# A change to the second attention of an eight-core kernel: 512-column probabilities, tokens weighed before the value projection, row maxima sent by DMA, and a new order of steps

## The chip, the cores and the metric

The kernel runs on the 8 cores of one Trainium2 chip. Each core takes 4 of the 32 images and shares nothing with the others. The metric is the device time of the slowest core in microseconds; the figure of a kernel is the median of its runs. A core has five engines that work side by side: TensorE (PE, with its weight loads as PEld), VectorE (DVE), ScalarE (ACT), GpSimd (POOL) and SyncE (SP, here only a queue for transfers).

## What is computed

One core's 4 images are 1024 tokens of 64 channels each. They go through a windowed attention and an MLP, a gated layer with a layer norm, a first full attention, a mixture of 32 experts over the top 8 tokens, a second full attention, and a router that mixes 2 of 8 experts. The change is in the second attention:

```python
def _L3_attn_ref(x, Wq, bq, Wk, bk, Wv, bv):
    TEMP = (2 * 64) ** 0.5
    q = jnp.einsum('bnf,of->bno', x, Wq) + bq
    k = jnp.einsum('bnf,of->bno', x, Wk) + bk
    v = jnp.einsum('bnf,of->bno', x, Wv) + bv
    scores = jnp.einsum('bnf,bmf->bnm', q, k) / TEMP
    alpha = jax.nn.softmax(scores, axis=-1)
    return jnp.einsum('bnm,bmf->bnf', alpha, v)
...
t = t + _L3_attn_ref(_ln_t(t), ...)
```

## The kernel before

**Stages and the order.** The program has the stages `setup`, `blocks` (windowed attention, MLP, gated layer), `attend` (first attention), `pool` (experts over top tokens), `qkv` (second attention, lines 1595 to 1904) and `route`. Each engine walks a list of its own, a text in `ORDER` (line 2177), whose words are a stage, a step, an image and a part: `qkv: score 1 3` is the step `score` of image 1, part 3. An engine does its steps in that order and no other; semaphores hold it where an input is late. So a step that waits also holds everything behind it on its engine.

**The second attention.** The work of an image is cut into 8 tiles of 128 queries. Values that need more than 16 bits go as a high and a low half in f16. For image n:

- `norm` normalises the tokens (POOL: `norm_rstd` line 104, `norm_apply` line 111, `cut_low` line 125), turns them (line 139) and takes them (line 150). `proj` (line 1805) makes q and k in 4 pieces of 512 columns and v in two pieces, 16 small matmuls (lines 1824, 1825). ACT takes the high halves (lines 1732, 1734, 1736), DVE the low ones (lines 1675, 1678, 1683, and 1681 for the last key tile's v, which stays f32).
- `range g` (line 1849): two matmuls of 512 columns give rough scores of query tile g. DVE takes the negative row maximum (line 1705).
- `row g`: PE turns the 128 maxima into a row (line 1859), DVE copies it (line 1709) into row 64 of `a_qm`, where it is subtracted by the score matmuls.
- `score g` (lines 1876, 1878): 16 matmuls of 128 columns, keys on the partitions. ACT takes the exponential of 128x1024 (line 1754) and rounds 7 of the 8 key tiles to f16 (line 1759, 896 columns). POOL makes their low halves (`cut`, line 1778, 896 columns).
- `weigh g`: the probabilities are the stationary operand, v moves with 66 columns: one f32 matmul for the last key tile (line 1891) and 21 in f16 (lines 1895 to 1897).
- `final p`: for every pair of tiles DVE inverts the two sums (line 1715) and adds the result to the tokens (line 1719, twice).

`pr`, `prh` and `prl` have 4 buffers, the score banks 2, and the weighed sums one bank, `ps_o`, so a pair's first `weigh` waits for the `final` before it. After the last `final` come `totals` (line 1575) and all `mix` steps of `route`.

## Time and profile before

| What | us |
|---|---|
| median of 3 runs | 403.42 (401.67 to 403.83) |
| time of the profiled execution | 400.28 |
| its span on the slowest core (core 2) | 398.5 |
| spans of the 8 cores | 395.1 to 398.5 |
| TensorE, VectorE, ScalarE, GpSimd busy | 309.2, 305.2, 283.9, 243.3 |
| second attention: first exponential to last `final` | 264.45 to 359.8 |
| first to last low half on GpSimd | 266.5 to 357.9 |

An engine's busy time is the union of its instructions. A row names the source line (L12 is line 12), the engine, the operation, its output and inputs by the program's names, and their shapes; "idle before" is how long the engine had nothing to do and what ended that.

### The profile page before, as it was taken

What the parts mean: (1) busy time and instruction counts of PE and PEld (TensorE: products, weight loads), DVE (VectorE), ACT (ScalarE), POOL (GpSimd) and SP (SyncE); (2) the same over time, 40 slices, a digit from 0 to 9 for tenths busy, and PEclk for the clock granted to TensorE, in tenths of its full rate; (3) what the DMA queues carried; (4) which work ended last, traced back from release to release, by engine and by line L of the source; (5) the groups of instructions that cost most, each with busy time, mean ns of one, the idle gap of its engine ahead of it and who ended that gap; (6) DMA issues with size and microseconds to landing.
All of it is one profiled execution on the core that took longest, in us unless ns stands there. A gap on an engine that the chain in (4) does not pass through costs nothing.

```text
span 398.5 us, 10398 instructions; the slowest of 8 cores (395.1 to 398.5 us)
## 1 busy us (share of the span) xinstructions
PE 309.2 (78%) x4296; PEld 221.1 (55%) x4296; DVE 305.2 (77%) x572; ACT 283.9 (71%) x479; POOL 243.3 (61%) x189
## 2 busy tenths in 40 slices
PE   0479698696784677899999965679979999987561
PEld 0346455464652545586866953248877878883210
DVE  6698758767768466767768786998888888778896
ACT  1446468959567287979789743538878897978995
POOL 7634345053776759648670183313579989998774
PEclk9999869889897589999999995879999999999997
DMA  7613340211010030201010100001000000000001
GB/s 167 142 40 87 70 112 24 58 54 50 7 56 2 0 81 2 79 3 26 2 28 2 30 15 0 13 15 28 16 2 15 3 16 3 2 4 0 30 26 53
DMA packets 8265, 13.57 MB, mean 34 GB/s; under 512 B 2420, under 2 KB 3769, under 8 KB 8218
## 3 DMA queue, kind: packets, MB, share of 16 engines
q1 hardware_dynamic: 6188, 8.15, 8.4%
q10 hardware_dynamic: 2030, 4.76, 4.4%
q8 instruction: 34, 0.56, 0.6%
q14 instruction: 13, 0.11, 0.1%
HBM read 6.74 MB, written 1.05 MB: 20 GB/s over the span
## 4 chain that ended last, share of the span: by engine, by line
PE 41%; DVE 20%; ACT 15%; POOL 8%; issue 5%; DMA 5%; SPq 3%; ACTq 0%; DVEq 0%
ACT f_mixed_s L2109 6%; PE banks L1172 4%; PE banks L1876 3%; PE banks L1878 3%; POOL work_rstd L104 3%; PE banks L1849 3%; DMA staged<-in_experts_dram 2%; POOL work_hl L125 2%; PE banks L139 2%; DVE bl_gll L582 2%; SPq L486 2%; DVE a_nmax L1705 2%; PE banks L896 2%; PE banks L1158 2%; DVE held L85 2%
## 5 line engine op out<-in xcount | busy, mean ns | idle before, releaser
L104 POOL TENSOR_TENSOR work_rstd<-work_ss,nhalf 128x8 f32<-128x8 f32 x28 | 50.2, 1792 | 58.2 <-DVE work_ss L98 58.1
L1778 POOL TENSOR_TENSOR a_prl<-a_pr,a_prh 128x896 f16<-128x896 f32 x32 | 60.2, 1898 | 27.1 <-ACT a_prh L1759 27.1
L1705 DVE TENSOR_REDUCE a_nmax<-banks 128x1 f16<-128x1024 f32 x32 | 39.2, 1224 | 5.1 <-PE banks L1849 4.0
L1754 ACT ACTIVATE a_pr<-banks 128x1024 f32<-128x1024 f32 x32 | 32.3, 1020 | 9.2 <-PE banks L1878 8.4
L1102 ACT ACTIVATE a_ex<-banks,shift 128x1024 f32<-128x1024 f32 x32 | 34.7, 1106 | 5.2 <-PE banks L1159 5.1
L1876 PE MATMUL banks<-a_qx,a_kh 128*128 128x128 f16 x256 | 32.0, 222 | 0.3 <-DVE a_qm L1709 0.3
L92 ACT ACTIVATE work_sq<-held 128x512 f32<-128x512 f32 x28 | 17.6, 628 | 20.4 <-DVE held L85 9.9
L1878 PE MATMUL banks<-a_qm,a_kl 128*128 128x128 f16 x256 | 32.0, 222 | 0.0
L125 POOL TENSOR_TENSOR work_hl<-work_xn,work_hl 128x504 f16<-128x504 f32 (+1 forms) x18 | 21.7, 1204 | 16.7 <-ACT work_hl L117 16.7
L1759 ACT ACTIVATE a_prh<-a_pr 128x896 f16<-128x896 f32 x32 | 29.6, 949 | 0.4
L1067 DVE TENSOR_TENSOR a_exl<-a_ex,a_exh 128x1024 f16<-128x1024 f32 x20 | 25.3, 1286 | 3.5 <-ACT a_exh L1109 3.4
L150 DVE COPY work_xT<-banks 128x1024 f16<-128x1024 f16 x24 | 16.4, 688 | 15.0 <-PE banks L139 14.9
L139 PE MATMUL banks<-half_consts,work_hl 128*128 128x128 f16 x224 | 20.1, 242 | 10.1 <-POOL work_hl L125 7.4
L1876 PEld LDWEIGHTS banks<-a_qx,a_kh 128*128 128x128 f16 x256 | 25.3, 99 | 2.7 <-DVE a_qm L1709 1.8
L2109 ACT ACTIVATE f_mixed_s<-banks,f_gates 128x64 f32<-128x64 f32 x112 | 26.6, 498 | 0.0
L1878 PEld LDWEIGHTS banks<-a_qm,a_kl 128*128 128x128 f16 x256 | 25.4, 99 | 1.2 <-issue 0.3
L1158 PE MATMUL banks<-work_xT 128*128 128x512 f16 x64 | 24.3, 380 | 1.1 <-ACT a_ex L1102 0.9
L139 PEld LDWEIGHTS banks<-half_consts,work_hl 128*128 128x128 f16 x224 | 15.7, 109 | 15.6 <-issue 9.0
L1159 PE MATMUL banks<-work_xT,a_xTb 128*128 128x512 f16 x64 | 24.3, 379 | 0.0
L111 POOL TENSOR_TENSOR work_xn<-held,work_rstd 128x512 f32<-128x512 f32 x22 | 23.4, 1064 | 1.3
L1172 PE MATMUL banks<-xn,a_ex 128*128 128x65 f32 x192 | 23.9, 275 | 0.1
L1896 PE MATMUL banks<-a_vl,a_prh 128*128 128x66 f16 x224 | 23.9, 192 | 0.0
(281 smaller groups left out, 1155.0 us busy)
## 6 DMA issues: line engine op xcount, KB each, us to landing
staged<-in_experts_dram ACTq DMA_DIRECT2D x8, 256.0 KB, 3.8
staged<-in_experts_dram ACTq DMA_DIRECT2D x4, 512.0 KB, 3.6
tokens<-in_x_dram SPq DMA_DIRECT2D x4, 256.0 KB, 6.9
bl_km<-qk_high SPq DMA_DIRECT2D x32, 32.0 KB, 2.0
a_xTb<-work_xT SPq DMA_DIRECT2D x8, 128.0 KB, 2.4
out_dram<-tokens SPq DMA_DIRECT2D x4, 256.0 KB, 2.2
bl_qg<-qk_high SPq DMA_DIRECT2D x12, 64.0 KB, 2.0
bl_km<-qk_low SPq DMA_DIRECT2D x16, 32.0 KB, 2.0
```

The costliest lines, as they stand in the source:

```text
L104: nc.gpsimd.tensor_tensor(w["rstd"], w["ss"], nhalf, ALU.pow).then_inc(ln["rstd"], 1)
L125: engine.tensor_tensor(w["hl"][:, :, low:low + n], x[:, :, 0:n], w["hl"][:, :, high:high + n], ALU.subtract).then_inc(ln["pair"], 1)
L139: last = nc.tensor.transpose(bank[:, g * P:(g + 1) * P], w["hl"][:, g, 0:2 * C], ident16)
L1102: nc.scalar.activation(exps(at), ps_s[:, m % 2], ACT.Exp, bias=shift[:]).then_inc(exped, 1)
L1158: nc.tensor.matmul(out, wk[ha]["xT"][:, tok], z, start=True, stop=False)
L1172: return nc.tensor.matmul(outs[ha][:, g], e[:, P * g:P * g + P], xn1[ha][:, m], start=m == 0 and g in FRESH[ha], stop=False, skip_group_ch ...
L1705: nc.vector.tensor_reduce(nmax[:, g, C:C + 1], ps_a, AX.X, ALU.max, negate=True).then_inc(maxed, 1)
L1754: nc.scalar.activation(pr[:, g % RING], ps_s[:, g % 2], ACT.Exp).then_inc(exped, 1)
L1778: nc.gpsimd.tensor_tensor(prl[:, r], pr[:, r, 0:P * SPLIT], prh[:, r], ALU.subtract).then_inc(low, 1)
L1876: nc.tensor.matmul(out, kh[h][:, keys], qx[h][:, queries], start=True, stop=False, skip_group_check=True)
L1878: last = nc.tensor.matmul(out, kl[h][:, keys], qm[h][:, queries], start=False, stop=True, skip_group_check=True)
L2109: ins = nc.scalar.activation(mixed_s[:, h, e, g // 2], ps_e[:, g % BANKS, C * e:C * e + C], ACT.Identity, scale=gates[q][h][:, g, e:e + 1] ...
```

## The change

**The value projection moves behind the weighing.** The attention weighs the normalised tokens `hl` themselves (high and low half as the stationary operand, 128 columns, and the high half alone for the low probabilities), with the probabilities as the moving operand of 512 columns. DVE copies the bank of sums (`take`), and four f32 matmuls of 66 columns (`turn`) multiply by the value weights `net.value`, which `setup` prepares once. The v pieces of `proj` and their ACT and DVE steps go. `final` now comes once in half an image, with 4 tiles.

**The unit is a half of 512 queries.** A score chunk is 2 key tiles by 512 queries: 4 matmuls of 512 columns in place of 16 of 128. A half has 4 chunks. All 8 key tiles now go as f16 pairs, so the `cut` of ACT and of POOL takes 1024 columns.

**Row maxima go by transfers.** The step `row` leaves PE and DVE; SP sends each tile's 128 maxima (one f16 on each of 128 partitions) into row 64 of `a_qm`. The first chunk of a half waits for 4 of them.

**Buffers and memsets.** Each image has work buffers of its own, so waits on a buffer's earlier user go. `constants` has 4 memsets of 128x1024 in place of 13 of several sizes. A dead branch of the first attention goes. All lists in `ORDER` are laid anew; of that diff a few lines stand here.

```diff
+            if j == 3:
+                at = COLS["v3"].start - c.start
+                dve.wait_ge(net.idents_loaded, 16)
+                nc.vector.tensor_copy(net.value[:, C + 1:C + 2], net.ident[:, C - 1:C])
+                nc.vector.tensor_scalar(net.value[:, 0:C + 1], fed_bank(j)[:, at:at + C + 1], IWS, None, ALU.mult)
...
+        def row(n, g):
+            if g % GROUP == 0:
+                if n or g:
+                    sp.wait_ge(rowed, 16 * (count(n, g) - 1))
+                if n >= 2:
+                    sp.wait_ge(scored, NT * (n - 1))
+                else:
+                    sp.wait_ge(set_up, 1)
+            sp.wait_ge(maxed, count(n, g))
+            sp.dma_start(qm[n % 2][C:C + 1, P * g:P * g + P], nmax[n % 2][:, g:g + 1]).then_inc(rowed, 16)
+
+        return {"copy": copy, "row": row}
...
-        def final(n, p):
-            h = n % 2
-
-            dve.wait_ge(weighed, count(n, 2 * p + 1))
+            nc.vector.tensor_reduce(nmax[n % 2][:, g:g + 1], ps_a, AX.X, ALU.max, negate=True).then_inc(maxed, 1)
+
+        def take(n, half):
+
+            if n:
+                dve.wait_ge(turned, half_count(n - 1, half))
+            dve.wait_ge(weighed, count(n, GROUP * half + GROUP - 1))
+            nc.vector.tensor_copy(sums[half][:], ps_o).then_inc(taken, 1)
+
+        def final(n, half):
+            dve.wait_ge(turned, half_count(n, half))
             nc.vector.reciprocal(rinv[:], outs[:, :, ONE]).then_inc(inverted, 1)
-            dve.wait_ge(inverted, pair_count(n, p))
-            for k in range(2):
-                tile = res[n][:, 2 * p + k, 0:V]
-                ins = nc.vector.scalar_tensor_tensor(tile, outs[:, k, 0:V], rinv[:, k:k + 1], tile, ALU.mult, ALU.add)
+            dve.wait_ge(inverted, half_count(n, half))
+            for r in range(GROUP):
+                tile = res[n][:, GROUP * half + r, 0:V]
...
-        def cut(n, g):
-            h = n % 2
-            r = g % RING
-            pool.wait_ge(high, count(n, g))
-            nc.gpsimd.tensor_tensor(prl[:, r], pr[:, r, 0:P * SPLIT], prh[:, r], ALU.subtract).then_inc(low, 1)
+        def cut(n, c):
+            r = c % RING
+            pool.wait_ge(high, count(n, c))
+            nc.gpsimd.tensor_tensor(prl[:, r], pr[:, r], prh[:, r], ALU.subtract).then_inc(low, 1)
...
             for h in range(2):
-                nc.gpsimd.memset(vh[h][:, :, ONE:ONE + 1], 1.0)
...
-                nc.gpsimd.memset(qm[h][C:P, :], 0.0)
-                ins = nc.gpsimd.memset(kl[h][C:P, :], 0.0)
...
+                nc.gpsimd.memset(qm[h][:], 0.0)
+                ins = nc.gpsimd.memset(kl[h][:], 1.0)
             ins.then_inc(set_up, 1)
 
...
+        def score(n, c):
+            h, half = n % 2, c // GROUP
+            if c % GROUP == 0:
+                if c == 0:
+                    pe.wait_ge(set_up, 1)
+                    pe.wait_ge(proj_low, PROJ)
+                    pe.wait_ge(copied[h], 32 * (n // 2) + 32)
+                pe.wait_ge(rowed, 16 * GROUP * half_count(n, half))
+            if past(n, c, 2):
+                pe.wait_ge(exped, count(n, c, 2))
+            queries = half_of(half)
+            for a in range(2):
+                j = 2 * (c % GROUP) + a
+                keys, out = slice(P * j, P * j + P), ps_s[:, c % 2, 512 * a:512 * a + 512]
+                nc.tensor.matmul(out, kh[h][:, keys], qx[h][:, queries], start=True, stop=False)
+                last = nc.tensor.matmul(out, kl[h][:, keys], qm[h][:, queries], start=False, stop=True)
+            last.then_inc(scored, 1)
+
+        def weigh(n, c):
+            h, r, half = n % 2, c % RING, c // GROUP
+            if c % GROUP == 0 and (n or half):
+                pe.wait_ge(added, half_count(n, half) - 1)
+            pe.wait_ge(low, count(n, c))
+            for a in range(2):
+                j, of = 2 * (c % GROUP) + a, slice(512 * a, 512 * a + 512)
+                nc.tensor.matmul(ps_o, wk[n]["hl"][:, j, 0:2 * C], prh[:, r, of], start=(j == 0), stop=False,
                                  skip_group_check=True)
-                last = nc.tensor.matmul(out, kl[h][:, keys], qm[h][:, queries], start=False, stop=True,
-                                        skip_group_check=True)
-            last.then_inc(scored, 1)
...
-            for j in range(SPLIT, NT):
-                nc.tensor.matmul(out, pr[:, g % RING, P * j:P * j + P], vf[h][:, j - SPLIT], start=(j == SPLIT),
-                                 stop=False, skip_group_check=True)
-            for j in range(SPLIT):
-                high_j, low_j = (s[:, g % RING, P * j:P * j + P] for s in (prh, prl))
-                nc.tensor.matmul(out, high_j, vh[h][:, j], start=False, stop=False, skip_group_check=True)
-                nc.tensor.matmul(out, high_j, vl[h][:, j], start=False, stop=False, skip_group_check=True)
-                last = nc.tensor.matmul(out, low_j, vh[h][:, j], start=False, stop=(j == SPLIT - 1),
-                                        skip_group_check=True)
+                last = nc.tensor.matmul(ps_o[0:C], wk[n]["hl"][:, j, 0:C], prl[:, r, of], start=False,
+                                        stop=(j == NT - 1), skip_group_check=True)
             last.then_inc(weighed, 1)
 
-        return {"norm": norm, "proj": project, "range": rank, "row": turn_max, "score": score,
-                "weigh": weigh}
+        def turn_back(n, half):
+            pe.wait_ge(taken, half_count(n, half))
+            for r in range(GROUP):
+                last = nc.tensor.matmul(outs[:, r], sums[half][:, P * r:P * r + P], net.value[:], start=True, stop=True)
+            last.then_inc(turned, 1)
+
+        return {"norm": norm, "proj": project, "range": rank, "score": score, "weigh": weigh, "turn": turn_back}
...
@@ -2530,51 +2469,54 @@
...
+        qkv: row 0 7
         pool: mask_cut 1
-        qkv: copy 2 0, copy 2 1, copy 3 0, copy 3 1
+        qkv: row 1 0, row 1 1, row 1 2, row 1 3, row 1 4, row 1 5, row 1 6, copy 2 0, row 1 7, copy 2 1, row 2 0
+        qkv: row 2 1, row 2 2, row 2 3, row 2 4, row 2 5, row 2 6, row 2 7, row 3 0, copy 3 0, copy 3 1, row 3 1
```

On GpSimd, in the second attention after the first image's 8 low halves (`a_prl`), these rows stand before the change; `work_rstd`, `work_xn` and `work_hl` are steps of a norm:

```order
L1778 TENSOR_TENSOR a_prl<-a_pr,a_prh 128x896 x8
L104 TENSOR_TENSOR work_rstd<-work_ss,nhalf 128x8
L111 TENSOR_TENSOR work_xn<-held,work_rstd 128x512
L125 TENSOR_TENSOR work_hl<-work_xn,work_hl 128x8x63
L1778 TENSOR_TENSOR a_prl<-a_pr,a_prh 128x896 x2
L104 TENSOR_TENSOR work_rstd<-work_ss,nhalf 128x8
L1778 TENSOR_TENSOR a_prl<-a_pr,a_prh 128x896
L111 TENSOR_TENSOR work_xn<-held,work_rstd 128x512
L1778 TENSOR_TENSOR a_prl<-a_pr,a_prh 128x896 x5
L125 TENSOR_TENSOR work_hl<-work_xn,work_hl 128x8x63
L104 TENSOR_TENSOR work_rstd<-work_ss,nhalf 128x8
```

and these after it:

```order
L1760 TENSOR_TENSOR a_prl<-a_pr,a_prh 128x1024 x8
L104 TENSOR_TENSOR work_rstd<-work_ss,nhalf 128x8
L111 TENSOR_TENSOR work_xn<-held,work_rstd 128x512
L125 TENSOR_TENSOR work_hl<-work_xn,work_hl 128x8x63
L1760 TENSOR_TENSOR a_prl<-a_pr,a_prh 128x1024 x3
L104 TENSOR_TENSOR work_rstd<-work_ss,nhalf 128x8
L111 TENSOR_TENSOR work_xn<-held,work_rstd 128x512
L1760 TENSOR_TENSOR a_prl<-a_pr,a_prh 128x1024
L125 TENSOR_TENSOR work_hl<-work_xn,work_hl 128x8x63
L1760 TENSOR_TENSOR a_prl<-a_pr,a_prh 128x1024 x4
```

The rows have 1024 columns for 896, the norm of image 2 is still ahead of image 1's first low half, and no norm step has left the queue.

On TensorE, in the changed order, from the end of `weigh 1 3`, the last of the second image's first half, to the start of `weigh 1 4` (`a_prh`, `a_prl` are probabilities, `work_hl` tokens, `L1821` and `L1822` are `score`, `L1803` is `range`, `L1841` is `turn`, `L139` the turn of image 3's tokens):

```order
L1832 MATMUL banks<-a_prh,work_hl 128x512
L1834 MATMUL banks<-a_prl,work_hl 64x512
L1821 MATMUL banks<-a_qx_159,a_kh_161 128x512
L1822 MATMUL banks<-a_qm_171,a_kl_169 128x512
L1821 MATMUL banks<-a_qx_159,a_kh_161 128x512
L1822 MATMUL banks<-a_qm_171,a_kl_169 128x512
L1803 MATMUL banks<-a_kh_160,a_qx_158 128x512 x2
L1841 MATMUL banks<-value,a_sums_166 128x66 x4
L139 MATMUL banks<-half_consts,work_hl 128x128 x8
L1803 MATMUL banks<-a_kh_160,a_qx_158 128x512 x2
L1832 MATMUL banks<-a_prh,work_hl 128x512
L1834 MATMUL banks<-a_prl,work_hl 64x512
```

Between the last `weigh` of a half and its `turn` stand one `score` and one `range`; between that `turn` and the next `weigh` stand the turn of a norm and one `range`.

On VectorE, around the end of the second attention's third image, before:

```order
L1705 TENSOR_REDUCE a_nmax<-banks 128x1
L1715 RECIPROCAL a_rinv<-banks 128x2
L1719 SCALAR_TENSOR_TENSOR held<-banks,a_rinv,held 128x65 x2
L1683 SCALAR_TENSOR_TENSOR a_vl_172<-banks,a_vh_170 128x7x65
L1705 TENSOR_REDUCE a_nmax<-banks 128x1
L1681 TENSOR_SCALAR a_vf_174<-banks 128x65
L1709 CAST a_qm_168<-banks 1x128 x2
L1715 RECIPROCAL a_rinv<-banks 128x2
L1719 SCALAR_TENSOR_TENSOR held<-banks,a_rinv,held 128x65 x2
L1705 TENSOR_REDUCE a_nmax<-banks 128x1 x2
```

and after:

```order
L1700 COPY a_sums_166<-banks 128x512
L1693 TENSOR_REDUCE a_nmax_173<-banks 128x1 x2
L1704 RECIPROCAL a_rinv<-banks 128x4
L1708 SCALAR_TENSOR_TENSOR held<-banks,a_rinv,held 128x65 x4
L1693 TENSOR_REDUCE a_nmax_173<-banks 128x1 x3
L98 TENSOR_REDUCE work_ss<-work_sq 128x8
L1693 TENSOR_REDUCE a_nmax_173<-banks 128x1 x3
L1700 COPY a_sums_167<-banks 128x512
L1704 RECIPROCAL a_rinv<-banks 128x4
```

The row copies (`L1709`) and v rows are gone, reciprocals cover 4 tiles, and each half has one copy of 128x512.

On VectorE at the start, at the second image's first turned tokens (`L150` behind `bl_qg`), before:

```order
L313 TENSOR_REDUCE su_wc<-su_wc 65x1
L314 SCALAR_TENSOR_TENSOR su_wc<-su_wc 65x64
L534 SCALAR_TENSOR_TENSOR qk_low<-banks,qk_high 128x1024
L541 COPY bl_qg<-qk_high 32x1024 x4
L541 COPY bl_qg<-qk_low 32x1024 x2
L79 TENSOR_REDUCE work_sum<-tokens 128x8
L85 SCALAR_TENSOR_TENSOR held<-work_sum,tokens 128x8x64
L150 COPY work_xT<-banks 128x1024
L1308 TENSOR_TENSOR w_99<-staged,w_99 64x1024
```

and after:

```order
L98 TENSOR_REDUCE work_ss<-work_sq 128x8
L1300 TENSOR_TENSOR w_100<-staged,w_100 64x1024
L539 SCALAR_TENSOR_TENSOR qk_low<-banks,qk_high 128x1024
L546 COPY bl_qg<-qk_high 32x1024 x4
L546 COPY bl_qg<-qk_low 32x1024 x2
L150 COPY work_xT<-banks 128x1024
L310 TENSOR_TENSOR su_wc<-su_wc 65x64
```

The sum and centring of the third image (`L79`, `L85`) no longer stand ahead of that copy.

On SyncE, the queue of the second attention's transfers (`L1658` is a row of maxima, `L1577` the experts' mask):

```order
L1577 DMA mask_parts<-f_rest 32x1024 x2
L1647 DMA a_qm_170<-a_qx_158 64x512
L1658 DMA a_qm_170<-a_nmax_172 1x128x1 x2
L1647 DMA a_qm_170<-a_qx_158 64x512
L1647 DMA a_qm_171<-a_qx_159 64x512 x2
L1658 DMA a_qm_170<-a_nmax_172 1x128x1 x6
L1577 DMA mask_parts<-f_prob 32x1024 x4
L1577 DMA mask_parts<-f_rest 32x1024 x2
L1658 DMA a_qm_171<-a_nmax_173 1x128x1 x7
```

The second image's rows stand behind the transfers of the second mask.

## Rows read from the trace of the kernel before

**Rows 1.** The page: span, and busy time of each engine.
```profile
span 398.5 us, 10398 instructions; the slowest of 8 cores (395.1 to 398.5 us)
...
PE 309.2 (78%) x4296; PEld 221.1 (55%) x4296; DVE 305.2 (77%) x572; ACT 283.9 (71%) x479; POOL 243.3 (61%) x189
```

**Rows 2.** Busy time by stretch; columns as in the first line.
```profile
core 2: us, PE busy (x) PEld busy (x) DVE busy (x) ACT busy (x) POOL busy (x), PEclk, DMA share, GB/s
...
120.00:140.00 20.00, 11.57 (x136) 8.15 (x137) 12.70 (x21) 9.84 (x16) 14.85 (x12) 0.61 0.00 1
140.00:160.00 20.00, 14.16 (x197) 8.71 (x194) 12.21 (x18) 16.55 (x24) 15.22 (x12) 0.96 0.15 41
...
300.00:320.00 20.00, 19.84 (x351) 16.75 (x351) 17.05 (x34) 17.57 (x23) 19.78 (x13) 1.00 0.04 9
320.00:340.00 20.00, 19.48 (x326) 16.21 (x324) 17.50 (x32) 16.92 (x22) 17.79 (x12) 1.00 0.04 9
```

**Rows 3.** Waits from 290 to 358 us: total, times, longest.
```profile
POOL a_prl L1778 <- ACT a_prh L1759: 7.2, 7, 3.8
...
PEld banks L1891 <- DVE held L1719: 2.6, 6, 0.9
```

**Rows 4.** GpSimd in order of time: start us, us, instruction.
```profile
266.54 1.88 POOL L1778 TENSOR_TENSOR a_prl<-a_pr,a_prh 128x896 f16<-128x896 f32 x1 [11.43 <-ACT a_prh L1759]
...
298.67 3.74 POOL L1778 TENSOR_TENSOR a_prl<-a_pr,a_prh 128x896 f16<-128x896 f32 x2
302.36 1.63 POOL L104 TENSOR_TENSOR work_rstd<-work_ss,nhalf 128x8 f32<-128x8 f32 x1
...
356.05 1.89 POOL L1778 TENSOR_TENSOR a_prl<-a_pr,a_prh 128x896 f16<-128x896 f32 x1 [0.32 <-ACT a_prh L1759]
```

**Rows 5.** Groups of instructions: busy us, mean ns of one, idle before.
```profile
L1778 POOL TENSOR_TENSOR a_prl<-a_pr,a_prh 128x896 f16<-128x896 f32 x32 | 60.2, 1898 | 27.1 <-ACT a_prh L1759 27.1
...
L1759 ACT ACTIVATE a_prh<-a_pr 128x896 f16<-128x896 f32 x32 | 29.6, 949 | 0.4
...
L1109 ACT ACTIVATE a_exh<-a_ex 128x1024 f16<-128x1024 f32 x20 | 20.6, 1053 | 0.2
...
L1709 DVE CAST a_qm<-banks 1x128 f16<-1x128 f32 x32 | 8.8, 287 | 3.9 <-PE banks L1859 3.2
...
L1683 DVE SCALAR_TENSOR_TENSOR a_vl<-banks,a_vh 128x455 f16<-128x455 f32 x4 | 2.5, 626 | 0.0
```

**Rows 6.** GpSimd's row of the same form with 1024 columns: min/median/max ns.
```profile
L1482 POOL TENSOR_TENSOR w<-staged,w x4: 2130/2360/3117, 118.1 to 204.1; 128x1024 f16<-128x1024 f32 x4
```

**Rows 7.** TensorE in order of time: `range`, `score` first and last, `weigh`.
```profile
310.41 0.59 PE L1849 MATMUL banks<-a_kh,a_qx 128*128 128x512 f16 x2
310.84 0.22 PE L1876 MATMUL banks<-a_qx,a_kh 128*128 128x128 f16 x1
...
311.68 0.22 PE L1878 MATMUL banks<-a_qm,a_kl 128*128 128x128 f16 x1
311.73 0.39 PE L1891 MATMUL banks<-a_vf,a_pr 128*128 128x66 f32 x2
311.96 0.19 PE L1895 MATMUL banks<-a_vh,a_prh 128*128 128x66 f16 x1
...
312.61 0.59 PE L1849 MATMUL banks<-a_kh,a_qx 128*128 128x512 f16 x2
```

**Rows 8.** VectorE in order of time: the last `final`, and a taken bank.
```profile
299.50 0.69 DVE L150 COPY work_xT<-banks 128x1024 f16<-128x1024 f16 x1 [1.33 <-PE banks L139]
...
359.11 0.17 DVE L1715 RECIPROCAL a_rinv<-banks 128x2 f32<-128x2 f32 x1 [0.79 <-PE banks L1897]
359.32 0.48 DVE L1719 SCALAR_TENSOR_TENSOR held<-banks,a_rinv,held 128x65 f32<-128x65 f32 x2
```

**Rows 9.** Transfers by size: KB each, median us to landing.
```profile
a_qm<-a_qx SPq DMA_DIRECT2D x8, 64.0 KB, 1.9
...
staged<-in_experts_dram ACTq DMA_DIRECT2D x8, 256.0 KB, 3.8
```

**Rows 10.** The chain that ended last, early pieces: start us, us, what.
```profile
24.99 0.70 DVE work_sum L79
25.71 0.69 DVE held L85
26.40 0.61 DVE work_xT L150
...
30.58 0.59 SPq L480
...
41.33 3.45 DMA bl_km<-qk_low
44.86 1.03 ACT qk_high L637
```

732 lines of the change are left out of this document (320 added, 412 removed).

## The prediction

> **What bounds the kernel now.** I read the page first: no engine is busy for more than 78% of the span [rows 1], so no single engine sets the time, and the question is which one sets it in the stage that changes. The stretches answer that: from 300 to 320 us TensorE is busy 19.84 and GpSimd 19.78 of 20 us; from 320 to 340 they are at 19.48 and 17.79, at a granted clock of 1.00 [rows 2]. VectorE (17.05) and ScalarE (17.57) have some room. So the second attention runs at the pace of two engines at once, and work added to either of them shows. The waits confirm it: in 68 us GpSimd waited 7.2 us for the f16 copies of ScalarE, 3.8 of it in one piece before the second image, and PE waited 2.6 us for `final` [rows 3]. Last I read GpSimd in order of time. The second image's first low half starts at 298.67, the last one of all at 356.05 and ends at 357.94 [rows 4]; the last `final` ends at 359.80 [rows 8], and only then can `totals` and `mix` go.
>
> Of the 59.3 us between 298.67 and 357.94, GpSimd's 24 low halves take 24 x 1.845 = 44.3 (the next instruction starts 3.69 us after a pair of them [rows 4]), 3.4 are idle (7.2 less the one piece of 3.8 [rows 3]), and the rest, 11.6, is three norms, one of this stage and two of `route`.
>
> **The change on TensorE: nothing.** A tile before: `range` 0.43, `score` 16 matmuls in 0.89, `weigh` 0.88 in all, from 311.73 to 312.61 [rows 7]; row turn about 0.06. A chunk after: `range` the same, `score` 4 matmuls at 0.215 (half of the 0.43 of a `range`) = 0.86, `weigh` 4 = 0.86. Per chunk 0.1 is saved, 0.8 an image, with 16 v matmuls of 0.03 each another 0.5; `turn` adds 8 f32 matmuls an image at 0.12 to 0.23 (the pair of instructions of one such matmul lasts from 311.73 to 311.96 [rows 7]), 1.0 to 1.8. The sum is zero within 0.5 us an image: 512 columns save no columns, and the weight loads that go were beside the matmuls.
>
> That reading has a rule against it. A 128-column matmul starts 0.056 us after the one before, a 512-column one 0.215 us [rows 7]. The Trainium skill, "TensorE: Matmul & The Clock Gate", section "Back-to-back issue gap", puts a stream of loads and matmuls at about 81 ns for 128 columns and 131 ns for 512. By that rule a chunk's `score` would fall from 1.30 to 0.52 us, and the whole stage by 32 x 0.78 = 25 us of TensorE time. The trace disagrees with it at both widths, and the trace decides.
>
> **GpSimd: the term that decides.** Its low half grows from 896 to 1024 columns. The row of the same form with 1024 columns has 2130 ns as its shortest, 2360 as its median, 3117 as its longest [rows 6], against a mean of 1898 [rows 5]. The shortest stands for an undisturbed one: 2130/1890 x 1.845 = 2.08; columns alone give 1024/896 x 1.845 = 2.11. I take +0.26 each. Over the 24 last ones that is +6.2 us. If the 3.4 us of idle time are swallowed entirely it is +2.8; I take half of them, **+4.5**. Ends: +2.8, and +11 with the median of rows 6 (24 x 0.46). The memsets of `constants` come before the stage, on an engine that is busy for 61% of the span [rows 1]; they get fewer and shorter, beside idle time, and are worth nothing.
>
> ScalarE's rounding grows from 949 to 1053 ns [rows 5], 3.3 us over 32; the v copies that go give 2.2 back. It has 2.4 of 20 us free [rows 2]: nothing, as long as GpSimd is the slower one.
>
> **The head of the stage, to the second image's first low half.** VectorE is the busy engine there. It loses 10 row copies of 0.287 (2.9 us), v of two images at 0.626 + 0.22 (1.7) [rows 5], and gets one bank copy of 0.69 [rows 8]: -3.9. Against that, the first chunk of each half waits for the maxima of 4 tiles and then for a transfer. The nearest transfer of this kind, 64 KB within the core, lands after 1.9 us [rows 9]; a row of maxima has 128 runs of two bytes, so 1.9 is the low end, and the high one is the 3.8 of a queue under load [rows 9]. I take 1.9, since 256 bytes are no load. For two halves on this path: +3.8, less the PE turn and copy that it replaces (0.4 each): +3.0. Sum **-0.9**. In later halves the maxima are ready 2.5 us or more of PE work ahead: covered, and what is uncovered (some 1 us a half) lies below GpSimd's pace. If GpSimd were not the bound it would cost 6 us.
>
> The Trainium skill speaks against such a transfer: "DMA: Bandwidth & Descriptors", section "Rules for kernel authors", has a strided last dimension lowered to one descriptor per element and asks to rearrange it. By that rule the landing would lie nearer to the upper end, 3.8 us more for two halves. Whether 128 runs of two bytes are slow no row here shows.
>
> The 32 row transfers share SP with the mask of the experts, and the second image's rows stand behind it. At 0.6 us an issue [rows 10], ten of them, four rows are late by some 4 us at about 285, when ScalarE is still at the first image: covered.
>
> **The tail.** After the last low half, before: `weigh`, reciprocal, two additions, 357.94 to 359.80 = 1.9 us [rows 4, 8]. After: `weigh` 0.86 and about 0.2 to drain, bank copy 0.69, `turn` 4 x 0.12 to 0.23 (0.7), reciprocal 0.17, four additions at 0.24 (1.0), hops 0.2 = 3.8. **+1.9**, on the path, since all `mix` steps wait for it. `route` itself is the same work and moves as a whole.
>
> **The new order elsewhere.** Two rows can be priced. The second image's first turned tokens no longer have the third image's sum and centring ahead of them (from 24.99 to 26.40 [rows 10]). Its q and k start the queue of transfers that ends with the landing at 44.86. **-1.1**, the lower of it and of what the change of ScalarE's order takes back (-1.4 to 0). The other moves ahead of the stage I can't price: the work is the same, and no engine is full there (from 120 to 160 the busiest, GpSimd, has 30.1 of 40 us [rows 2]). I take 0, with -8 to +4 as bounds.
>
> **Sum.** +4.5 - 0.9 + 1.9 - 1.1 = +4.4. Against the profiled execution's 400.28 (span 398.5 and 1.8 around it) 404.7; the median of the runs, 403.42, is 3.1 above that execution, so the median after is **407.8**.
>
> **The rivals.**
>
> 1. *The order wins where nothing is full.* Between 120 and 160 us the wait for each step's input sets the pace, not an engine's work; a list laid anew can take out waits there. For it: 40 us with 30.1 busy. Against it: the steps that it moves have moved by a place or two. It decides from 6.4 us on, where it outweighs the rest and brings the time 0.5% under before; at 10 us the time is 397.8. I give 0.28, and 399.5 as its centre (8 us).
> 2. *The stage takes the longer low halves into its idle time.* GpSimd's idle 27.1 us [rows 5] lie mostly before 298.67. If the first image's chunks come closer together, since a half's 4 chunks are ready at once, the second image starts 4 us earlier: 403.5. Against it: norm 2 is still ahead of that first low half, and it waits for the experts. 0.14.
> 3. *The one bank of sums binds.* Each half now needs copy, turn and `final` (0.69 + 0.7 + 1.2 = 2.6 us and waits on VectorE behind a reduction of 1.2) before the next `weigh`, and TensorE has 1.3 to 2.2 us of other steps laid in between. At 1 to 1.5 us for each of 7 halves TensorE, full at 19.84 of 20, falls behind GpSimd: +8 more, 415. 0.12.
> 4. *512 columns are denser* (the rule above). Then TensorE is never late, GpSimd's idle time goes, and the stage gives +2.8 in place of +4.5, and `turn` at its shortest, 0.3 less: 405.8. The rows speak against it; 0.04.
>
> **How the numbers follow.** The forecast holds 0.42, with a range of its own from 404 to 411. What a measurement of this kernel can tell from no change is about 0.5%, 2.0 us: faster is below 401.4, slower above 405.4. Faster: rival 1, 0.28. Same: rival 2 and small parts of the forecast and rival 4, 0.19. Slower: 0.53. The range from 398 to 414.5 leaves out the far part of rivals 1 and 3, about 2 in 10.
>
> **What would show it.** Low halves of 2.1 us on GpSimd (at 2.4 the sum is short); 24 of them after the second image's first, which starts near 298; the last one ending near 362; `mix` beginning 3.8 us after that; row transfers landing after 2 us; TensorE's `score` matmuls 0.215 us apart. Wrong would be: a first low half several us off 266.5 (the order decided, rival 1), PE waits on `final` or on the rows above 8 us (rival 3), or GpSimd with many gaps after 298.

## The result, and the profile of the changed kernel

The changed kernel takes **429.66 us** (median of 4 runs, 429.23 to 432.22), the kernel before 402.55 beside it (4 runs, 400.16 to 403.83): ratio 1.069, 95% interval 1.065 to 1.073. It is slower by 27 us, where the forecast had 4.4, and it lies above the range's end of 414.5.

The page (span, busy time, the costliest groups):
```profile
span 427.5 us, 8277 instructions; the slowest of 8 cores (418.6 to 427.5 us)
...
PE 327.0 (76%) x3272; PEld 190.0 (44%) x3272; DVE 299.1 (70%) x534; ACT 286.7 (67%) x475; POOL 243.5 (57%) x180
...
L1760 POOL TENSOR_TENSOR a_prl<-a_pr,a_prh 128x1024 f16<-128x1024 f32 x32 | 67.7, 2129 | 38.6 <-ACT a_prh L1742 38.5
```
GpSimd's busy time is what it was [rows 1] and its low half takes the 2.13 us that I had estimated, but its idle time before low halves rose from 27.1 [rows 5] to 38.5 us. TensorE alone is much busier, by 18 us, with a quarter fewer instructions. GpSimd in order of time, with the rows that answer to [rows 4]:
```profile
272.53 2.13 POOL L1760 TENSOR_TENSOR a_prl<-a_pr,a_prh 128x1024 f16<-128x1024 f32 x1 [14.79 <-ACT a_prh L1742]
...
306.49 4.22 POOL L1760 TENSOR_TENSOR a_prl<-a_pr,a_prh 128x1024 f16<-128x1024 f32 x2
...
380.08 2.12 POOL L1760 TENSOR_TENSOR a_prl<-a_pr,a_prh 128x1024 f16<-128x1024 f32 x1 [0.90 <-ACT a_prh L1742]
```
These marks, read on all eight cores, cut the span into stretches. Each mark is taken at its median over the cores and a stretch is the distance between two of them, so a column's stretches add up to its span within 0.1 or so (exp. is an experiment below):

| us | before | after | exp. 1 | exp. 2 | exp. 3 | exp. 9 | exp. 15 |
|---|---|---|---|---|---|---|---|
| start to first q copy (ACT a_qx) | 249.4 | 248.7 | 249.6 | 247.8 | 247.7 | 248.2 | 247.8 |
| to the first low half | 15.4 | 20.2 | 20.4 | 18.8 | 18.5 | 18.4 | 18.2 |
| to the second image's first | 32.3 | 33.0 | 32.2 | 32.5 | 30.5 | 30.9 | 30.7 |
| to the end of the last one | 59.3 | 75.7 | 71.3 | 71.9 | 65.7 | 65.7 | 65.1 |
| tail | 40.4 | 45.7 | 43.9 | 45.3 | 44.0 | 41.2 | 41.5 |
| span | 396.8 | 423.2 | 417.2 | 416.2 | 406.5 | 404.2 | 403.4 |

So 16.4 of the 26.4 us come between the second image's first low half and the last, 5.3 in the tail, 4.8 ahead of the first low half. Stretches of that part (columns as in [rows 2]):
```profile
300.00:320.00 20.00, 17.49 (x85) 7.07 (x85) 12.13 (x19) 14.26 (x18) 16.75 (x11) 1.00 0.04 7
320.00:340.00 20.00, 18.92 (x89) 7.96 (x87) 14.54 (x23) 13.70 (x16) 16.32 (x10) 1.00 0.03 2
```
GpSimd fell from 19.78 to 16.75 of 20 us. TensorE is at 87 to 95 of 100. Is it full, or idle? In order of time it shows something that busy time hides. Two of four score matmuls, then (past a projection) the first weighings of a pair of chunks:
```profile
343.23 0.39 PE L1821 MATMUL banks<-a_qx,a_kh 128*128 128x512 f16 x1 [0.41 <-DMA a_qm<-a_nmax]
343.45 0.38 PE L1822 MATMUL banks<-a_qm,a_kl 128*128 128x512 f16 x1
...
344.67 0.38 PE L1832 MATMUL banks<-a_prh,work_hl 128*128 128x512 f16 x1
344.97 0.40 PE L1834 MATMUL banks<-a_prl,work_hl 128*64 128x512 f16 x1
345.31 0.39 PE L1832 MATMUL banks<-a_prh,work_hl 128*128 128x512 f16 x1
345.63 0.40 PE L1834 MATMUL banks<-a_prl,work_hl 128*64 128x512 f16 x1
```
A score matmul starts 0.22 us after the one before, as I had forecast. A weighing matmul starts 0.33 us after: 512 columns all the same, but its stationary goes from 128 columns (128\*128, high halves) to 64 (128\*64, low halves) and back. The weight loads of the same moments:
```profile
344.45 0.10 PEld L1832 LDWEIGHTS banks<-a_prh,work_hl 128*128 128x128 f16 x1
344.97 0.11 PEld L1834 LDWEIGHTS banks<-a_prl,work_hl 128*64 128x64 f16 x1 [0.42 <-issue]
345.31 0.10 PEld L1832 LDWEIGHTS banks<-a_prh,work_hl 128*128 128x128 f16 x1 [0.23 <-issue]
```
The load for the matmul of 344.67 runs at 344.45, beside the matmul ahead of it. Where the width changes, the load starts only with its own matmul: it is no longer hidden, 0.11 us each time. A step of four takes 1.31 instead of 0.87 us.

It is not the number of columns as such. The kernel before had a narrower stationary between wide ones too, the row turn with 65 columns (128\*65), and lost nothing by it:
```profile
321.78 0.59 PE L1849 MATMUL banks<-a_kh,a_qx 128*128 128x512 f16 x2
322.21 0.22 PE L1859 MATMUL banks<-half_consts,a_nmax 128*65 128x128 f16 x1
322.26 0.38 PE L397 MATMUL banks<-work_xT,wa 128*128 128x512 f16 x1
```
```profile
321.99 0.11 PEld L1859 LDWEIGHTS banks<-half_consts,a_nmax 128*65 128x65 f16 x1
```
The turn starts 0.43 us after a pair of 512-column matmuls (2 x 0.215), the next matmul 0.05 us after it, and the load of 65 columns runs 0.22 us ahead of its matmul. So "change of width" here and below means 128 to 64 columns and back; 128 to 65 and back is free.

The second suspect is in the waits (272 to 385 us: total, times, longest) and in the answer on the tile of maxima, where the score (L1821) waits for a transfer and the range (L1803) for VectorE's maximum before it:
```profile
ACT a_pr L1736 <- PE banks L1822: 19.1, 10, 6.0
...
PEld banks L1834 <- issue: 18.2, 64, 0.8
PEld banks L1832 <- issue: 10.5, 45, 0.4
```
```profile
L1658 SPq DMA_DIRECT2D a_qm<-a_nmax x32: 468/469/600, 258.0 to 365.7; - x32
...
  PEld banks L1803: 10.1, 8
  PE banks L1821: 6.7, 7
  PE banks L1803: 6.1, 8
  PEld banks L1821: 5.2, 4
...
DMA to landing us min/median/max: 2.8/2.8/5.5
```
A row of 128 two-byte maxima lands after 2.8 us, at most 5.5, where I took 1.9. ScalarE waits for TensorE, GpSimd for ScalarE, and TensorE, in order, stops at the first score of a half, in 7 of the 8 halves.

The tail, in the chain that ended last (start us, us, what):
```profile
385.00 0.35 PE banks L1834
385.44 0.70 DVE a_sums L1700
386.19 1.12 PE banks L1841 x8
387.55 0.87 DVE held L1708 x4
```
The last low half ended at 382.20, the last `final` ends at 388.42: 6.2 us, where 1.9 were before [rows 4, 8]. TensorE still has 3.2 us of weighing to do when GpSimd is done.

### The profile page after: what moved, and what is told of

Same layout as the page of the kernel before. It is cut to its first block, busy times and chain, and to the rows that moved or that the text cites. A ratio compares the mean times of both kernels' runs of the same rounds, so it can differ in the third digit from the quotient of the medians.

```text
span 427.5 us, 8277 instructions; the slowest of 8 cores (418.6 to 427.5 us)
## 1 busy us (share of the span) xinstructions
PE 327.0 (76%) x3272; PEld 190.0 (44%) x3272; DVE 299.1 (70%) x534; ACT 286.7 (67%) x475; POOL 243.5 (57%) x180
## 4 chain that ended last, share of the span: by engine, by line
PE 48%; DVE 23%; ACT 11%; DMA 7%; POOL 5%; issue 4%; ACTq 0%; SPq 0%; DVEq 0%
PE banks L1164 5%; DMA a_qm<-a_nmax 5%; DVE a_nmax L1693 4%; PE banks L1834 4%; PE banks L1832 3%; ACT f_mixed_s L2051 3%; PE banks L1821 3%; PE banks L1150 3%; PE banks L1151 3%; PE banks L1822 2%; PE banks L1803 2%; PE banks L139 2%; DVE bl_gll L587 2%; POOL work_rstd L104 2%; DMA su_twice<-const_twice_dram 2%
## 5 line engine op out<-in xcount | busy, mean ns | idle before, releaser
L1760 POOL TENSOR_TENSOR a_prl<-a_pr,a_prh 128x1024 f16<-128x1024 f32 x32 | 67.7, 2129 | 38.6 <-ACT a_prh L1742 38.5
L104 POOL TENSOR_TENSOR work_rstd<-work_ss,nhalf 128x8 f32<-128x8 f32 x28 | 48.3, 1725 | 59.8 <-DVE work_ss L98 59.8
L1742 ACT ACTIVATE a_prh<-a_pr 128x1024 f16<-128x1024 f32 x32 | 33.4, 1054 | 1.1 <-PE banks L1834 0.4
L1821 PE MATMUL banks<-a_qx,a_kh 128*128 128x512 f16 x64 | 25.3, 395 | 7.1 <-DMA a_qm<-a_nmax 6.7
L139 PE MATMUL banks<-half_consts,work_hl 128*128 128x128 f16 x224 | 19.8, 242 | 11.6 <-POOL work_hl L125 6.6
L1066 DVE TENSOR_TENSOR a_exl<-a_ex,a_exh 128x1024 f16<-128x1024 f32 x20 | 23.9, 1219 | 6.5 <-ACT a_exh L1101 6.5
L98 DVE TENSOR_REDUCE work_ss<-work_sq 128x8 f32<-128x520 f32 x28 | 19.2, 690 | 10.8 <-ACT work_sq L92 10.5
L2051 ACT ACTIVATE f_mixed_s<-banks,f_gates 128x64 f32<-128x64 f32 x112 | 26.5, 498 | 0.0
L1834 PE MATMUL banks<-a_prl,work_hl 128*64 128x512 f16 x64 | 26.0, 407 | 0.0
L1832 PE MATMUL banks<-a_prh,work_hl 128*128 128x512 f16 x64 | 25.1, 392 | 0.8 <-DVE held L1708 0.8
L150 DVE COPY work_xT<-banks 128x1024 f16<-128x1024 f16 x24 | 16.4, 688 | 13.0 <-PE banks L139 10.6
L1822 PE MATMUL banks<-a_qm,a_kl 128*128 128x512 f16 x64 | 25.3, 395 | 0.0
L1803 PE MATMUL banks<-a_kh,a_qx 128*128 128x512 f16 x64 | 19.7, 390 | 7.1 <-DVE a_nmax L1693 6.1
L1164 PEld LDWEIGHTS banks<-xn,a_ex 128*128 128x128 f32 x192 | 23.8, 200 | 1.4 <-ACT a_ex L1094 1.0
```

What stands on the lines that cost most here:

```text
L104: nc.gpsimd.tensor_tensor(w["rstd"], w["ss"], nhalf, ALU.pow).then_inc(ln["rstd"], 1)
L1164: return nc.tensor.matmul(outs[ha][:, g], e[:, P * g:P * g + P], xn1[ha][:, m], start=m == 0 and g in FRESH[ha], stop=False, skip_group_ch ...
L1760: nc.gpsimd.tensor_tensor(prl[:, r], pr[:, r], prh[:, r], ALU.subtract).then_inc(low, 1)
L1821: nc.tensor.matmul(out, kh[h][:, keys], qx[h][:, queries], start=True, stop=False)
L1822: last = nc.tensor.matmul(out, kl[h][:, keys], qm[h][:, queries], start=False, stop=True)
L1832: nc.tensor.matmul(ps_o, wk[n]["hl"][:, j, 0:2 * C], prh[:, r, of], start=(j == 0), stop=False, skip_group_check=True)
```

## The experiments

Three theories. **N**: the stationary's change of width takes TensorE time in a stage where it sets the pace. **D**: the landing of the row maxima is not covered. **G**, my forecast's: GpSimd's longer low halves. By the ratios to the kernel before, each run on the same chip as it (us = ratio less 1, times 403; an interval of a ratio is ±0.004 to ±0.008, 2 to 3 us, and that of a difference between two experiments about 3 us):

| exp. | edit | ratio | above before, us |
|---|---|---|---|
| - | the change as it is | 1.069 | 27.8 |
| 1 | wide stationary | 1.050 | 20.1 |
| 2 | no landing | 1.049 | 19.7 |
| 3 | 1 and 2 | 1.024 | 9.7 |
| 4 | weighing matmuls in pairs | 1.059 | 23.6 |
| 5 | 1, maxima by TensorE's turn | 1.064 | 25.6 |
| 6 | 3, shorter low halves | 1.023 | 9.4 |
| 7 | 3, sums read from SBUF, no turn | 1.095 | 38.1 |
| 8 | kernel before, new order ahead of the stage | 0.9985 | -0.6 |
| 9 | 3, no copy, no turn | 1.018 | 7.1 |
| 10 | 1, ranges earlier | 1.062 | 24.9 |
| 11 | shorter low halves alone | 1.066 | 26.5 |
| 12 | 3, ranges earlier | 1.059 | 23.9 |
| 13 | 3, scores wait for no maximum | 1.023 | 9.3 |
| 14 | 3, 6 and 9 | 1.014 | 5.6 |
| 15 | 14 and 13 | 1.013 | 5.2 |
| 16 | 3, ranges spaced | 1.058 | 23.5 |
| 17 | 1, ranges spaced | 1.100 | 40.3 |
| 18 | 14, ranges spaced | 1.044 | 17.8 |

**1. One width of stationary.** The result is the whole one; the sums' lower 64 rows take one more product.
```diff
-last = nc.tensor.matmul(ps_o[0:C], wk[n]["hl"][:, j, 0:C], prl[:, r, of], start=False,
+last = nc.tensor.matmul(ps_o, wk[n]["hl"][:, j, 0:2 * C], prl[:, r, of], start=False,
```

> One edit: the weighing matmuls of the low halves (L1834) take all 128 columns of the tokens in two halves as their stationary, as those of the high halves (L1832) do, instead of the first 64. The sum of both halves is still what the projection takes. Theory N (the change of the stationary's width is the cost): in the changed kernel a weighing matmul starts 0.33 us after the one before it (344.67, 344.97, 345.31, 345.63), and its weight load only when that one is over, where score matmuls of equal width follow each other at 0.22 us with the load ahead. 128 weighing matmuls x 0.11 = 14 us of TensorE, on the path nearly everywhere after the second image's first low half. So weighing at 0.22 us a matmul, 4 x 0.22 = 0.87 a half step instead of 1.31, and a time 10 to 14 us below the changed kernel's 429.7: 416 to 420. Theory D (the row transfers are the cost, TensorE has time left): the pitch may fall to 0.22, the time by less than 4 us: 426 or more.

TensorE in order of time, then who waited for the row maxima:
```profile
339.64 0.38 PE L1832 MATMUL banks<-a_prh,work_hl 128*128 128x512 f16 x1
339.85 0.38 PE L1834 MATMUL banks<-a_prl,work_hl 128*128 128x512 f16 x1
```
```profile
  PE banks L1821: 10.9, 8
  PEld banks L1803: 10.5, 10
  PE banks L1803: 6.3, 9
```
The pitch fell to 0.22 at once, with twice the columns of stationary. Of 14 us of TensorE's time 7.7 came off the kernel (the medians: 6.7); the rest became waiting, for landings above all, 6.7 to 10.9 us. N's mechanism stands, its price was half.

**2. No landing.** Scores wait for the maxima, not for the transfers, which go to a spare row; the maxima are not subtracted.
```diff
-sp.dma_start(qm[n % 2][C:C + 1, P * g:P * g + P], nmax[n % 2][:, g:g + 1]).then_inc(rowed, 16)
+sp.dma_start(spare[:, P * g:P * g + P], nmax[n % 2][:, g:g + 1]).then_inc(rowed, 16)
...
-pe.wait_ge(rowed, 16 * GROUP * half_count(n, half))
+pe.wait_ge(maxed, GROUP * half_count(n, half))
```

> The scores wait for the row maxima themselves and no longer for their landing: the transfers are still issued, but land in a spare row that nothing reads. What it leaves out: the maxima are not subtracted (the row in the stationary's partner stays zero), and the exponentials take a hundredth of the score so that they stay finite. Theory D: landing takes 2.8 us median and 5.5 at most, eight times, and the chain of waits has some 21 us of it, so the time falls by 8 to 16 us: 414 to 422. Theory N: TensorE is busy for 87 to 95 of 100 in the stage, waits for landings add to 5 us before its matmuls from 272 to 385 and 3 us at the head: 2 to 7 us, 423 to 428.

8.1 us by the ratios, 7.8 by the medians: the low end of D, a little above N's bound. The landing costs as much as the width.

**3. Both.**

> Both edits together (the low halves' weighing with 128 columns of stationary; scores that don't wait for the landing, maxima left out). Theory N and D each with its share: if they add up, 14 + 5 = 19 us below 429.7: about 411. If both only uncover the next limit (GpSimd at 24 x 2.13 after the second image's first, or the one bank of sums), less than the larger of the two plus 2. Under D alone it is no better than the second experiment.

18.1 us by the ratios (16.5 by the medians) beside 7.7 and 8.1 alone: they add up. The 2 us beyond the sum are within the intervals; if they are real, each cost had been hiding a part of the other. The second image's first low half comes 1.3 us later after the first q copy than in the kernel before (18.5 and 30.5 beside 15.4 and 32.3); from there to the last it takes 6.4 us longer.

**4. Change of width or narrowness?** Each step makes its two wide matmuls first, then its two narrow ones.

> Only the order within a weighing step is another: the two matmuls with 128 columns of stationary first, then the two with 64, instead of alternating. Of the four starts within and after a step, two follow a matmul of the same width. If it is the change of width that costs (N), the second of each kind starts 0.22 us after the first, and 0.33 stays for the other two: 2 x 0.11 x 32 = 7 us of TensorE less, 422 to 425. If it is the narrow stationary itself that loads late, only the start after a wide one is 0.22: narrow after narrow stays 0.33, wide after wide 0.22: 3.5 us less, 425 to 428. D: no change over 2 us.

Weight loads in order of time, pairs in one row:
```profile
342.04 0.14 PEld L1834 LDWEIGHTS banks<-a_prl,work_hl 128*64 128x64 f16 x2 [0.42 <-issue]
342.58 0.11 PEld L1837 LDWEIGHTS banks<-a_prh,work_hl 128*128 128x128 f16 x2 [0.41 <-issue]
343.12 0.14 PEld L1834 LDWEIGHTS banks<-a_prl,work_hl 128*64 128x64 f16 x2 [0.42 <-issue]
343.67 0.11 PEld L1803 LDWEIGHTS banks<-a_kh,a_qx 128*128 128x128 f16 x2 [0.41 <-issue]
```
Each pair, narrow or wide, takes 0.54 us: 0.22 within and 0.33 at the change. A narrow stationary that always loaded late would make 0.66 of a narrow pair. It is the change. The time fell by 4.2 us (about ±3), again some half of the 7 us that TensorE saves.

**5. Maxima by TensorE's turn.** Whole computation. The row is made by four turning matmuls into the bank of ranges and one copy, with one step more on both engines for each half.
```diff
+def turn_max(n, half):
+    pe.wait_ge(maxed, count(n, GROUP * half + GROUP - 1))
+    for r in range(GROUP):
+        last = nc.tensor.matmul(ps_a[0:C + 1, P * r:P * r + P], nmax[:, GROUP * half + r], net.ident16, ...)
```

> The whole computation, with two edits to the changed kernel: the low halves' weighing takes 128 columns of stationary (as in the first experiment), and the row of maxima is made as in the kernel before, by TensorE and VectorE: four matmuls of 65x128 turn the four maxima of a half into the bank of the ranges, one VectorE copy of 1x512 puts them into the row, and the transfers of maxima are gone. Theory N and D: the first experiment gave 6.7 us, landing another 9.8 on top of it (422.9 to 413.1). The turn and copy put about 0.3 + 0.7 us behind the last maximum where the landing put 2.8, so 60 to 80 of 100 of the 9.8 comes back: 415 to 418 beside 403.3 for the kernel before. If it is not the landing's duration but the four maxima that the first score of a half waits for, only 3 us or less come back: 420 or more.

Slower than with the transfers (exp. 1), by 5.5 us. The copy's own answer shows a new wait:
```profile
L1686 DVE CAST a_qm<-banks x8: 681/689/689, 266.8 to 368.0; 1x512 f16<-1x512 f32 x8
...
  PE banks L1799: 7.0, 5
  PE banks L1825: 5.5, 3
```
Now the next range (L1799), in the same bank, waits as well as the score (L1825): 12.5 us before matmuls, where the landing had 10.9. With the waits for the maxima themselves it is 18.2 us beside 17.2, and 32 turning matmuls stand in TensorE's queue, so this is a part of the 5.5 us; the rest is not shown. The shorter path holds TensorE in two places where the longer one held it in one.

**6 and 11. GpSimd's low halves** of 896 columns, in exp. 3's kernel and in the changed kernel.
```diff
-nc.gpsimd.tensor_tensor(prl[:, r], pr[:, r], prh[:, r], ALU.subtract)
+nc.gpsimd.tensor_tensor(prl[:, r, 0:896], pr[:, r, 0:896], prh[:, r, 0:896], ALU.subtract)
```

> The third experiment's kernel (wide stationary, no waiting for the landing, maxima left out), and GpSimd makes low halves of 896 columns instead of 1024, as in the kernel before (1.88 us instead of 2.13); the last 128 columns of the low halves stay zero, so that part of the sums is left out. If GpSimd's pace decides as my prediction had it, 24 low halves after the second image's first give 24 x 0.25 = 6 us back: 407. If TensorE and the handing over of the one bank of sums decide, less than 2 us: 411 or more.

> The changed kernel as it is (429.7), with low halves of 896 columns instead of 1024 on GpSimd (the last 128 stay zero, so that part of the sums is left out). This is the term on which my forecast stood, taken away alone: it would be 4.5 us. By theory N and D GpSimd waits 38.5 us for its inputs in the stage and decides nothing: under 1.5 us, 428 to 430.

0.3 and 1.3 us by the ratios, within their intervals; the medians are 1.8 apart in exp. 6 and not at all in exp. 11. From the second image's first low half to the last, where my forecast had put the term, it is 65.3 beside 65.7, and 75.5 beside 75.7: 0.2 to 0.4 us.

**7 and 9. Copy and turn of the sums** left out. In exp. 7 the turn goes and the last step reads the copied sums; in exp. 9 both go, the last step reads the bank, and its reciprocal is a copy. A cut of exp. 9's edit:
```diff
-dve.wait_ge(turned, half_count(n, half))
+dve.wait_ge(weighed, count(n, GROUP * half + GROUP - 1))
...
```

> The third experiment's kernel, and the projection of the sums is left out: the four f32 matmuls of a half (0.84 us of TensorE) are gone, the last step reads the copied sums in their place (and copies where it took a reciprocal), and the next half's weighing waits only for the copy. Theory B (the one bank of sums, handed over by copy, turn and last step, with the turn's own time on TensorE, is what is left): 7 halves behind the first x 0.85 of TensorE = 6 us, and up to 1.1 + 0.9 a half where TensorE waited for the last step, which the trace has at under 2 us in all: 405 to 408. Theory G (GpSimd decides by then): less than 2 us, 411 or more.

> The third experiment's kernel (413.1), and both the copy of the sums and the matmuls that turn them are left out: the last step reads the bank of sums itself, as it stands (its layout is then wrong, and it copies where it took a reciprocal), so what is left out is the projection behind the weighing. It mends the seventh experiment, whose last step read both operands from SBUF and took 0.98 us for 0.28. Theory B (projection of the sums is the rest of the loss): TensorE has 8 x 0.84 us less, and between the end of a half's weighing and the next half's stand 1.1 instead of 2.7 us; at the end of the stage 1.8 us fewer: 405 to 408. Theory G (GpSimd's pace is next): under 3 us, 410 or more.

Exp. 7 got 28 us slower, by something new (last section), so it measures nothing of the turn. Exp. 9 does: 2.7 us by the ratios (about ±3), and the table of stretches puts it in the tail, 44.0 to 41.2; inside the stage nothing moved (65.7 both). The bank that is handed over costs once, at the end.

**8. The new order ahead of the stage**, in the kernel before.

> The kernel BEFORE, where up to the second attention's first step every engine takes its steps in the changed kernel's order; from there on the old order, and nothing else of the change. The trace of the changed kernel has its last group of steps before the second attention 1.5 us later (247.04 beside 245.56), where I had forecast 1.1 us earlier. If the new order costs that: 404 to 406 beside 403.3. If the 1.5 us come from GpSimd's or the transfers' part of the change: 402.5 to 403.5. My prediction's term would give 402.2.

Ratio 0.9985, interval 0.995 to 1.002: no loss, and no gain that this can tell from none.

**10 and 12. Can the order cover the landing?** Ranges stand up to three steps earlier.

> The first experiment's kernel (wide stationary, whole computation, 422.9), with TensorE's range steps behind the first image's first half up to three steps earlier, one other step between two of them where that is to be had, and VectorE's maxima moved so that they stand in the order of their producers; nothing else. The transfers stay. If the landing costs because the order leaves too little between the fourth maximum and the half's first score, 5 to 8 of the 9.8 us that landing was worth come back: 415 to 418. If the ranges that are now earlier only hold TensorE back in another place (they wait for the maximum before them, 1.24 us), 2 us or less, or slower: 421 to 426.

> The third experiment's kernel (413.1) with the earlier ranges of the tenth: here there is no landing to hide, so it shows what the moved ranges do by themselves. If bunched ranges, which wait for the maximum before them (7.8 us of waits from 299 to 365 in that experiment's trace), are what is left of the loss: 408 to 410. If they only move the wait: 412 to 415. The difference to the tenth is the landing that the earlier ranges leave uncovered.

Who waited for the row maxima in exp. 10 (in exp. 1: 10.9 at L1821, 6.3 at L1803, 10.5 at its load):
```profile
  PEld banks L1803: 19.5, 18
  PE banks L1803: 10.8, 16
  PE banks L1821: 2.1, 2
```
The landing was covered, 10.9 to 2.1 us, and the time rose by 4.8. The one pair of banks for ranges makes TensorE wait for the maximum before, and that took the gain back; what made it slower came on top. On core 2 from 262 to 390 us, before matmuls, the landing fell from 9.4 to 2.2 and the maxima rose from 2.8 to 9.1, while waits for VectorE's halves of the projection (`a_kl`, `a_qx`) rose from 0.6 to 5.9 and for exponentials (`a_pr`) from 0.3 to 2.4. Exp. 12 has the price of the order without a landing: 14 us. Inside the stage, of the orders that ran on the changed kernel, the change's own is the best.

**13, 14, 15. What is left when all is out.**

> The third experiment's kernel (413.1), and the scores wait for no maximum at all (they are still made, and each range still waits for the one before it); the maxima are left out of the result there already. In the changed kernel the first score of a half needs four maxima, in the kernel before each score its own one. If that is part of the 10 us that are left: 407 to 410. If the order of steps puts the maxima well ahead of the scores: 412 to 414.

> The third experiment's kernel with the ninth's and the sixth's edits together (no copy and turn of the sums; low halves of 896 columns): what is left out is the maxima, the projection behind the weighing and the last 128 columns of the low halves. Ninth alone 3.1 us, sixth alone 1.7: if they add up 408.3; if GpSimd's pace only comes to the fore when TensorE has less to do, more: 404 to 407. If neither is the rest of the loss: 409 to 411.

> The fourteenth with the thirteenth's edit: every cost that I have named for the changed kernel is out (the change of stationary width, the landing, the four maxima ahead of a half, copy and turn, the longer low halves). If these are all there is, it stands at the kernel before or under it: 399 to 404. If it stays above 406, the new order of steps, or something that I haven't named, costs the rest.

Four maxima instead of one: nothing (exp. 13). All together still leaves 5.2 us (interval 1.8 to 8.5), and 65.1 us where the kernel before has 59.3. TensorE's stretch from 318 to 340, and who waited for the maxima over the stage (core 2):
```profile
318.00:340.00 22.00, 18.60 (x88) 7.68 (x87) 14.08 (x23) 18.75 (x22) 16.30 (x11) 1.00 0.05 6
```
```profile
  PEld banks L1807: 14.8, 15
  PE banks L1807: 8.3, 12
```
TensorE has less work than the kernel before had (19.84 and 19.48 of 20 us [rows 2]), and stops before ranges (L1807): 8.3 us in all, where the kernel before stopped for maxima for 3.1 us, 2.2 of them at row turns and 0.9 at a range. In the stretch from the second image's first low half to the last, exp. 15 and then the kernel before:
```profile
PE banks L1807 <- DVE a_nmax L1694: 4.2, 6, 1.3
```
```profile
PE banks L1859 <- DVE a_nmax L1705: 0.3, 1, 0.3
```
Both lines are the same on all eight cores. On core 2 TensorE works 2.7 us less in that stretch (54.7 beside 57.4) and idles 10.3 of 65.1 us, where it idled 1.8 of 59.3; nearly half of the added idle time is these waits for maxima. That places the 5.8 us in the order of TensorE's and VectorE's steps; it is read from waits, and no run takes them away.

**16, 17, 18. Ranges spaced.** At least 1.7 us of other steps between two of TensorE's ranges.

> The third experiment's kernel (wide stationary, no landing, maxima left out; 1.024 times the kernel before, about 413). Behind the first image's seventh range, TensorE's ranges are put anew so that at least 1.7 us of other steps lie between two, wherever the scores allow; VectorE's maxima stand in the same order as their ranges. A range can start 1.49 us after the end of the one before (the maximum takes 1.24), and in the changed kernel's order ranges of images 2 to 4 have 0.6, 0.4, 0.9, 0.0 and 0.9 us of other work between them, where the least in the kernel before is 1.5: 4 to 5 us of waiting. Theory S (spacing is the rest of the loss): 408 to 410, and from the second image's first low half to the end of the last 60 to 62 us instead of 65.7. If the moved steps only shift the wait, as in the twelfth: 413 or more.

> The first experiment's kernel (wide stationary, whole computation, 1.050 times the kernel before, about 423) with the same spaced order. The landing is there again: if the spaced ranges cover it as well as the changed kernel's order did, the 4 us of theory S come off: 418 to 420. If they bring the fourth maximum of a half closer to its first score (it now has 1.7 to 3 us of other steps for a landing of 2.8), the landing takes them back: 421 to 425.

> The fourteenth experiment's kernel (maxima, projection behind the weighing and the last 128 columns of the low halves left out; 1.014 times the kernel before, about 409) with the spaced order. With theory S all that I have named is then out: 403 to 406, ratio 1.00 to 1.01. If S is wrong it stays at 1.014.

All three got slower, by 12 to 20 us. Waits of exp. 16 from 262 to 390:
```profile
POOL work_rstd L104 <- DVE work_ss L98: 14.7, 4, 5.8
...
PEld banks L1804 <- DVE a_nmax L1694: 7.4, 9, 1.8
...
PE banks L139 <- POOL work_hl L125: 5.2, 3, 2.2
```
The first of these waits was 4.4 us in exp. 3. Maxima that I moved on VectorE now stand ahead of the next images' sums, so GpSimd's norms and TensorE's turns are late. My order undid more than it mended, so it tells nothing for or against spacing as such. What has the last 5 us stays **open**: the new order inside the stage is the candidate, and the two orders that I put in its place, ranges earlier and ranges spaced, could not show it.

No version of the change beats the kernel before. The best with the whole computation is exp. 1, 5% above it.

## Why the prediction was wrong, point by point

**"The change on TensorE: nothing"** is the step that failed first. Columns, range and score were right (0.43, 0.86), and `turn` was within its bounds (0.84 a half, from 348.58 to the next step at 349.42: 1.7 an image, of 1.0 to 1.8). `weigh` at 0.86 was wrong: 1.31. I took the pitch from score and let it stand for a sequence whose stationaries alternate between 128 and 64 columns; no row that I had set down had that alternation. The edit that takes it out alone is worth 6.7 to 7.7 us. The Trainium skill has the rule that I should have weighed: "TensorEngine Tiling (Array Packing)", section "Key Properties", says that changing the tiling mode drains TensorE, and the section "Available Configurations" lists 128×128 and 128×64 as two configurations.
**"512 columns save no columns"** held against the rule that I had cited (the Trainium skill, "TensorE: Matmul & The Clock Gate", section "Back-to-back issue gap"): 0.22 us for 512 columns in the kernel before, the changed one and exp. 1, so 131 ns was not seen, and rival 4 falls.

**"In later halves ... covered"** failed next, and the landing was taken too short: 2.8 us at the median and 5.5 at most, not 1.9 with 3.8 as the upper end. TensorE waited for it in 7 of 8 halves. I named the price "if GpSimd were not the bound": 6 us. It was 8. With TensorE at 19.84 of 20 [rows 2] a stop of TensorE cannot hide behind GpSimd, and I had that row before me. The rule that I cited against the transfer (the Trainium skill, "DMA: Bandwidth & Descriptors", section "Rules for kernel authors") agrees in its direction with 2.8 beside the 1.9 of a contiguous transfer. That the 128 runs of two bytes make the 0.9 us is not shown by a run.

**"GpSimd: the term that decides", +4.5.** The duration was near (2.13 against 2.08 to 2.11), the role wrong: 0 to 1.8 us. GpSimd and TensorE were both full before; the change gave the first 0.26 a chunk and the second 0.44 and stops.

**The head, -0.9.** In the changed kernel +5.5 (4.8 and 0.7); without width and landing still +1.3 (3.1 and -1.8), where my terms without their transfers say -4.7. VectorE's saved work did not shorten the way to the first low half.

**The tail, +1.9**, measured 5.3 (the stretch), 1.8 of it with the width (exp. 1), 2.8 with copy and turn (exp. 9), the rest under 1. I had the same terms, but one chunk's `weigh` where TensorE was 3.2 us behind, and 0.7 for a `turn` of 1.12.

**The new order, -1.1**: exp. 8 has -0.6, interval -2.0 to 0.8, so it stays undecided. Inside the stage I took 0, and some 5 us (1.8 to 8.5) are unexplained there.

**Rival 3** (415) came nearest in time, by a mechanism that exp. 9 prices at 2.7 us, in the tail alone. Of the signs that I had set down, one spoke clearly: many gaps on GpSimd in the later images, 11 with 12.1 us behind its pair at 306.49, where the kernel before had 6 with 3.4. The others would have misled. PE waits were 6.7 us on the rows and 0.8 on `final`, under the 8 us that I had named, since much of the loss was no wait at all but a longer pitch. And the first low half came at 272.5, 6 us off 266.5, which I had put down to rival 1's order ahead of the stage; it comes behind the first q copy, in the stage itself.
